# Another order for the opening and the plan of a two-block transformer kernel

## What was changed

The mask rows (`mk`) leave VectorE's list and become part of the fixed opening; clearing lane 1's `k_raw` goes to the opening's end; one of the three loads of each raw context part of lane 0 goes from SyncE's queue to ScalarE's; ScalarE issues a one-element exponential ahead of its list; three warm-up matmuls instead of five follow the head product. Some costs and start times in the plan are altered, and `BONUS` holds another set of ranks, windows and load times, so that the order of the steps on every engine and the number of later warm-up matmuls can differ throughout. The steps themselves stay.

```diff
-WARM_US, WARM_SHARE, WARM_MOST, WARM_FIRST, WARM_NEXT = 0.22, 0.6, 40, 7, 5
+WARM_US, WARM_SHARE, WARM_MOST, WARM_FIRST, WARM_NEXT = 0.22, 0.6, 40, 7, 3
...
-    ("tensor", "qp"): 0.87, ("scalar", "qp"): 0.72, ("vector", "qp"): 0.66,
-    ("scalar", "kt"): 0.72, ("vector", "ka"): 0.66, ("gpsimd", "ka"): 1.4,
+    ("tensor", "qp"): 0.87, ("scalar", "qp"): 0.77, ("vector", "qp"): 0.66,
+    ("scalar", "kt"): 0.8, ("vector", "ka"): 0.66, ("gpsimd", "ka"): 1.4,
...
-    ("vector", "m1"): 2.4, ("vector", "mk"): 0.8, ("vector", "turn"): 0.13,
+    ("vector", "m1"): 3.4, ("vector", "turn"): 0.13,
...
-FREE_AT = {"tensor": 5.2, "vector": 3.6, "scalar": 3.2, "gpsimd": 4.2, "sync": 4.0}
-LANDS = {("vector", ("mk", 0, 0)): 3.4, **{("tensor", ("qp", 0, 0, c)): 5.6 for c in range(PAIRS)},
-         **{("scalar", ("kt", 0, 0, c)): 7.2 if c else 5.0 for c in range(PAIRS)}}
+FREE_AT = {"tensor": 5.4, "vector": 7.0, "scalar": 4.6, "gpsimd": 4.8, "sync": 4.6}
+LANDS = {**{("tensor", ("qp", 0, 0, c)): 5.4 for c in range(PAIRS)},
+         **{("scalar", ("kt", 0, 0, c)): 8.2 if c else 6.8 for c in range(PAIRS)}}
...
-BONUS = {('window', 'tensor'): 0.1, ('window', 'vector'): 0.1, ('window', 'scalar'): 0.1, ('window', 'gpsimd'): 0.6,
-         ('window', 'sync'): 0.3, ('at', 'ctx1'): 5.6, ('at', 'x0'): 29.5, ('at', 'x1'): 30.8, ('at', 'w_out'): 12.7,
-         ('at', 'sides'): 27, ('at', 'xT1'): 4.9, ('at', 'rows0'): 16.5, ('at', 'ff1_00'): 21.9, ('at', 'ff1_01'): 22.1,
...
+BONUS = {('window', 'tensor'): 0.1, ('window', 'vector'): 0, ('window', 'scalar'): 0, ('window', 'gpsimd'): 0,
+         ('window', 'sync'): 0.6, ('at', 'ctx0'): 26.9, ('at', 'ctx1'): 21.5, ('at', 'x0'): 16.8, ('at', 'x1'): 44.3,
+         ('at', 'w_out'): 4.2, ('at', 'mask1'): 33.4, ('at', 'sides'): 28.2, ('at', 'xT1'): 0.6, ('at', 'ff1_00'): 28.4,
+         ('at', 'ff1_01'): 8.6,
...
-        first = ([(G, EARLIER[n])] if n in EARLIER else []) + ([(V, ("mk", 0, 0))] if n == "mask1" else [])
+        first = ([(G, EARLIER[n])] if n in EARLIER else [])
...
-    p.add(V, ("m1", 0, 0), "m1", [(G, ("load", "mask1", 0)), (V, ("mk", 0, 0))])
+    p.add(V, ("m1", 0, 0), "m1", [(G, ("load", "mask1", 0))])
...
-    p.add(V, ("mk", 0, 0), "mk")
...
-            p.add(Y, ("rows", l, s), "dma", scores_done if l else [(V, ("mk", 0, 0))], kb=ROWS_KB,
+            p.add(Y, ("rows", l, s), "dma", scores_done, kb=ROWS_KB,
...
             def _(sp):
                 sp.dma_start(consts[:], dram["consts"]).then_inc(landed["consts"], 16)
                 sp.wait_ge(raw_cleared, 1)
-                raw_pairs(0, 0, 1, "kraw0_first")
+                for r in (0, 1):
+                    sp.dma_start(*raw_pairs(r, 0, 1)).then_inc(landed["kraw0_first"], 16)
                 sp.wait_ge(raw_cleared, 2)
-                raw_pairs(0, 1, PAIRS, "kraw0")
+                for r in (0, 1):
+                    sp.dma_start(*raw_pairs(r, 1, PAIRS)).then_inc(landed["kraw0"], 16)
...
                 act.dma_start(mask0_raw, dram["mask0"].partition_broadcast(MAX_ROWS)).then_inc(landed["mask0"], 16)
+                act.wait_ge(raw_cleared, 1)
+                act.dma_start(*raw_pairs(2, 0, 1)).then_inc(landed["kraw0_first"], 16)
+                act.wait_ge(raw_cleared, 2)
+                act.dma_start(*raw_pairs(2, 1, PAIRS)).then_inc(landed["kraw0"], 16)
+
+                act.wait_ge(warm_ready, 1)
+                nc.scalar.activation(probs[:, 0, 0, 0, 0:1], warm_in[:, 0, 0:1], ACT.Exp)
...
                 nc.vector.memset(q0_w.rearrange("p c (x r) -> p c x r", r=PARTS)[:, :, :, R_ROWS:PARTS], 0.0)
-                nc.vector.memset(k_raw[:, 1], 0.0).then_inc(raw_cleared, 1)
                 dve.wait_ge(landed["consts"], 16)
                 nc.vector.tensor_reduce(less[:], ...).then_inc(less_ready, 1)
+                dve.wait_ge(landed["mask0"], 16)
+                nc.vector.tensor_scalar(rows[:, 0:LANES].rearrange("p s k -> p (s k)"), mask0_raw, 0.0, L0_MASKED,
+                                        ALU.is_equal, ALU.mult).then_inc(rows_ready, 1)
+                nc.vector.tensor_scalar(rows[:, ZEROS], mask0_raw[:, 0:S], 0.0, None, ALU.mult).then_inc(rows_ready, 1)
                 dve.wait_ge(heads_product, 1)
                 nc.vector.tensor_scalar(q0_w..., q0_from...).then_inc(q0_ready, 1)
+                nc.vector.memset(k_raw[:, 1], 0.0).then_inc(raw_cleared, 1)
...
-                    elif kind == "mk":
...
```

(11 more changed lines are left out.)

## What the kernel has to compute

```python
# block 0: cross attention of x on ctx, 16 heads of 16, per-head 16x16 weights
q, k, v = query.reshape(B,-1,16,16) @ wq, key.reshape(B,-1,16,16) @ wk, value.reshape(B,-1,16,16) @ wv
scores = where(mask0 == 0, -1e20, einsum('bqhd,bkhd->bhqk', q, k))
out = einsum('bhqk,bkhd->bqhd', softmax(scores / sqrt(256)), v).reshape(B, S, 256)
x = layernorm(out @ w_out + b_out + query, g1, beta1)
x = layernorm(relu(x @ w_ff1 + b_ff1) @ w_ff2 + b_ff2 + x, g2, beta2)
# block 1: pre-norm decoder block
h = layernorm(x); x = x + mha(h, h, h, mask1)      # mask1: 256 x 256
h = layernorm(x); x = x + mha(h, ctx, ctx, None)
h = layernorm(x); x = x + relu(h @ ff_w1 + ff_b1) @ ff_w2 + ff_b2
```

## The kernel as it stood

| | before |
|---|---|
| median of 3 runs | 226.27 us (225.74 to 227.33) |
| profiled execution, own time | 226.29 us |
| its span on the slowest core | 224.1 us (cores 220.3 to 224.1) |
| PE busy | 195.9 us, 87% |
| DVE busy | 154.2 us, 69% |
| ACT busy | 101.5 us, 45% |
| POOL busy | 72.3 us, 32% |
| chain that ended last | PE 56%, DVE 29%, ACT 4%, issue 3%, POOL 3%, DMA 2% |

### Its profile

The page is one execution under the profiler, slowest core; times in us unless marked ns, Lnnn a source line. Parts: engine busy times, 40 slices in busy tenths (PEclk is TensorE's granted clock), DMA queues, the critical chain, the costliest instruction groups (busy, mean ns, idle before and its releaser), DMA issues.

```text
span 224.1 us, 3901 instructions; the slowest of 8 cores (220.3 to 224.1 us)
## 1 busy us (share of the span) xinstructions
PE 195.9 (87%) x1560; PEld 135.2 (60%) x1561; DVE 154.2 (69%) x273; ACT 101.5 (45%) x161; POOL 72.3 (32%) x104
## 2 busy tenths in 40 slices
PE   8669558949969999888999998999788998999994
PEld 3225324525449899665866656677354554789993
DVE  7498967994894216787998877568997977641001
ACT  0756249845653624121325555640227767361210
POOL 4757453780575856342000114102100005040000
PEclk9988889995999999999999999999999999999999
DMA  4761250530271421052160500052321003100011
GB/s 115 237 184 60 82 178 18 190 108 3 73 263 31 173 81 50 0 203 81 45 239 6 167 10 3 3 185 105 140 99 48 3 7 110 80 0 3 0 47 47
DMA packets 7457, 19.47 MB, mean 87 GB/s; under 512 B 1164, under 2 KB 1564, under 8 KB 7088
## 3 DMA queue, kind: packets, MB, share of 16 engines
q0 software_dynamic: 2512, 10.69, 14.4%
q1 hardware_dynamic: 4632, 8.26, 10.5%
q10 hardware_dynamic: 296, 0.28, 0.4%
HBM read 12.02 MB, written 0.52 MB: 56 GB/s over the span
## 4 chain that ended last, share of the span: by engine, by line
PE 56%; DVE 29%; ACT 4%; issue 3%; POOL 3%; DMA 2%; SPq 1%; DVEq 0%; ACTq 0%; POOLq 0%
PE one_ps L1203 13%; PE one_ps L1357 9%; DVE m_tok L1088 9%; PE pair_ps L1397 7%; PE one_ps L1415 6%; PE pair_ps L1392 5%; PE one_ps L1339 5%; PE one_ps L1294 3%; PE one_ps L1209 3%; DVE hx L1190 3%; DVE nm_tok L1110 3%; DVE normal_t L1131 2%; ACT probs L978 2%; DVE pv_t L1120 2%; PE pair_ps L1209 1%
## 5 line engine op out<-in xcount | busy, mean ns | idle before, releaser
L1088 DVE TENSOR_REDUCE m_tok<-pair_ps 128x4 f32<-128x1024 f32 x48 | 56.8, 1214 | 6.8 <-PE pair_ps L1397 6.7
L978 ACT ACTIVATE probs<-pair_ps 128x1024 f32<-128x1024 f32 x48 | 47.1, 1020 | 28.2 <-PE pair_ps L1397 26.0
L1357 PE MATMUL one_ps<-ff_w,hid 128*128 128x256 f32 x128 | 29.4, 379 | 0.0
L1146 DVE TENSOR_TENSOR y<-one_ps,res 128x512 f32<-128x512 f32 x10 | 6.9, 691 | 31.2 <-PE one_ps L1357 23.7
L1203 PE MATMUL one_ps<-hT,ff_w 128*128 128x256 f32 x192 | 26.4, 292 | 1.2 <-DVE hT L1068 1.2
L1397 PE MATMUL pair_ps<-k_stack,q_stack 64*128 64x256 f32 x192 | 24.1, 338 | 3.4 <-DVE k_stack L1019 2.2
L1203 PEld LDWEIGHTS one_ps<-hT,ff_w 128*128 128x128 f32 x192 | 24.2, 189 | 2.7 <-issue 2.3
L1357 PEld LDWEIGHTS one_ps<-ff_w,hid 128*128 128x128 f32 x128 | 23.6, 190 | 2.9
L962 ACT ACTIVATE hid<-one_ps,col 128x256 f32<-128x256 f32 x32 | 13.4, 470 | 26.2 <-PE one_ps L1203 26.2
L1415 PE MATMUL one_ps<-probs,v_ones 128*32 128x256 f32 x384 | 25.0, 388 | 0.0
L1397 PEld LDWEIGHTS pair_ps<-k_stack,q_stack 64*128 64x128 f32 x192 | 15.9, 191 | 13.5 <-issue 5.4
(11 more groups left out here) (115 smaller groups left out, 294.3 us busy)
## 6 DMA issues: line engine op xcount, KB each, us to landing
q_stack<-qT SPq DMA_DIRECT2D x12, 256.0 KB, 2.5
ff_w<-in_ff POOLq DMA_DIRECT2D x4, 512.0 KB, 5.4
ff_w<-in_ff POOLq DMA_DIRECT2D x2, 1024.0 KB, 7.6
ff_w<-in_qkv POOLq DMA_DIRECT2D x2, 768.0 KB, 5.0
k_stack<-kT SPq DMA_DIRECT2D x6, 256.0 KB, 2.5
k_stack<-ctxT SPq DMA_DIRECT2D x6, 256.0 KB, 2.5
row<-in_rows POOLq DMA_DIRECT2D x2, 512.0 KB, 4.0
probs<-in_ctxT POOLq DMA_DIRECT2D x3, 256.0 KB, 4.7
```

The lines of the kernel that those rows point to most:

```text
L978: nc.scalar.activation(probs[:, UNIT["probs", key], kt].rearrange("p n s -> p (n s)"), pair_ps[:, UNIT["pair", step]].rearrange("p h k s - ...
L1088: nc.vector.tensor_reduce(found, pair_ps[:, UNIT["pair", step]], AX.X, ALU.max).then_inc(taken(step).sem, 1)
L1357: mm = nc.tensor.matmul(d[:, t], hid[:, k, P * t:P * t + P], ff2_w[:, l, k], start=(k == t == 0), stop=(k == NF - 1), skip_group_check=True)
```

## A guess before measuring

Bound by TensorE and VectorE in turns, but until layer 0's scores run by a chain of hops between engines. 226.3 less 3.8 (the 1.9 and about half of the 3.7) is 222.5 us, range 218.0 to 227.5.

## Measured

The kernel now needs 1.7% more time.

| | before | after |
|---|---|---|
| median of 4 runs each | 226.0 us (225.71 to 227.33) | 230.56 us (228.34 to 231.19) |
| ratio to the kernel before, 95% interval | | 1.0173 [1.0093, 1.0253] |
| profiled execution, own time | 226.29 us | 230.75 us |
| its span on the slowest core | 224.1 us (cores 220.3 to 224.1) | 228.6 us (cores 222.6 to 228.6) |

A forecast was written before the change was run, and what follows sets the result against it.

The forecast's parts named there:

- up to 5.6 us at the first score: Opening chain, layer 0: first queries about 1.9 us earlier plus up to 3.7 us from moving layer 1's first mask conversion.
- the one left unpriced: Everything behind the opening: the new rank list reorders it, and nothing in the profile prices that; no size given.
- The first query product 0.6 us earlier: Opening: three warm-up matmuls instead of five, and VectorE not clearing lane 1 first, start this product about 0.6 us earlier.
- The table load off the path: Opening, ScalarE: its 1.28 us table load, made during the wait for the constants, leaves the path of the first queries.
- The 4.5 us of mask work that would fall elsewhere: Layer 1's first mask conversion on VectorE: only moved, into a busy stretch; in the slower case among the row maxima.
- The way to the other side: Whole kernel: mask work, later lane 1 keys and idle TensorE take back the gain plus 3 us, about 229 us; chance 0.15.

## Looking back

### Why the prediction was wrong

The forecast was a gain: 222.5 us, because the opening would save up to 5.6 us at the first score and two thirds of that would last. The kernel went to 230.56 us. The step that failed was the one left unpriced: the new order of the steps behind the opening entered the sum at zero. With the new opening put alone into the old order the kernel took 226.09 us (ratio 1.0007 [0.9986, 1.0027]), so the opening is worth nothing there; with the new order behind the old opening it took 234.1 us (ratio 1.0392 [1.0354, 1.0431]), 8.3 us more than before. **The main cause of the loss is the new order**, with its load times and later warm-up matmuls, which were not tried apart. It acts in three places.

**The first place**, which sets the late cores apart, is at 20 to 31 us. The new order puts three of lane 1's keys behind ScalarE's wait for the folded output weight (3.94 us on the slowest core) and one load's gate, so that GpSimd adds to them in one run just when VectorE wants to negate the first row maxima. An instruction of 0.17 us then lasts 1.2 us on five cores and 3.47 us on three. Those three make their first exponential at 31.0 to 31.6 us, the others at 27.8 to 29.0, and they are the late ones at layer 0's end. Two swaps that make the keys and their additions first brought all first exponentials to 25.9 to 27.8 us and the time to 227.21 us (ratio to the kernel before 1.0016 [0.9981, 1.0051]), 3.3 us below the new kernel. The kernel before has such waits too (1.28 and 1.18 us for two instructions on its slowest core), and first exponentials at 29.1 to 32.6 us, so up to there the long negation takes away a gain on three cores and does not make them later than all cores before. Of the 4.4 us by which the slowest core is behind the median one at the end of layer 0, 2.1 are there at the first exponential.

The Trainium skill, page "SBUF — State Buffer", section "SBUF: two separate sides", says that VectorE and GpSimd share one pair of ports as an exclusive lock: a GpSimd instruction, or a VectorE instruction that uses the pair (one in a mode with two ports, or with two inputs in SBUF while GpSimd reads there), holds it to its end if it started first, and the other blocks. The trace agrees with the lock (a negation waits out an addition of 1.24 us) and goes further: on three cores it waits out three additions.

**The second place** is between the two sums of layer 0: 13.9 to 15.1 us on every core, where before it was 11.5 to 12.5, and with the two swaps still 13.9 to 15.1. Most of it can be read, though no run tried it. After (slowest core):

```profile
68.09 0.45 DVE L1141 STREAM_TRANSPOSE attn<-normal_t 128x256 f32<-128x256 f32 x1
...
68.59 1.77 PE L1206 MATMUL one_ps<-hT,ff_w 128*128 128x256 f32 x12
70.20 1.03 PE L1342 MATMUL one_ps<-o_w,attn 128*128 128x256 f32 x4
...
71.32 0.69 DVE L1149 TENSOR_TENSOR y<-one_ps,res 128x512 f32<-128x512 f32 x1 [2.79 <-PE one_ps L1342]
```

Before (its slowest core):

```profile
67.13 1.13 PE L1339 MATMUL one_ps<-o_w,attn 128*128 128x256 f32 x4 [0.63 <-DVE attn L1138]
...
68.36 0.69 DVE L1146 TENSOR_TENSOR y<-one_ps,res 128x512 f32<-128x512 f32 x1 [1.28 <-PE one_ps L1339]
```

The new order puts 1.77 us of a feed-forward product ahead of the last part of lane 1's output product, and the sum waits 2.7 to 2.8 us on all cores instead of 1.28.

**The third place** is layer 2. Its stretch takes 34.8 instead of 31.4 us on every core, and with the two swaps still 34.8 on seven cores (38.2 on the eighth, where the granted clock was 0.67 to 0.69 of full from 164 to 180 us, and 1.00 on another core). With the swaps the gains against the kernel before, by the medians of the cores, are 3.4 us up to layer 0's first sum, 1.7 us from its second sum to layer 1's last and 0.4 us at the end; they offset the 2.0 us of the second place and the 3.4 us of layer 2, which is why that kernel stands level with the one before and not ahead. The two traces show what the order changes in layer 2. After (slowest core):

```profile
148.29 1.93 PE L1418 MATMUL one_ps<-probs,v_ones 128*32 128x256 f32 x32
...
150.22 1.68 PE L1206 MATMUL one_ps<-hT,qkv_w 128*128 128x256 f32 x12
...
152.30 1.15 ACT L914 ACTIVATE ff_w<-ff_w 128x512 fp32r<-128x512 f32 x2 [2.55 <-DMA ff_w<-in_ff]
...
153.36 0.82 ACT L946 ACTIVATE qT<-one_ps,col 128x256 fp32r<-128x256 f32 x2
...
155.00 0.68 DVE L1149 TENSOR_TENSOR y<-one_ps,res 128x512 f32<-128x512 f32 x1
...
158.32 0.98 PE L1400 MATMUL pair_ps<-k_stack,q_stack 64*128 64x256 f32 x12
...
169.67 0.17 DVE L1110 TENSOR_SCALAR nm_tok<-m_tok 128x16 fp32r<-128x16 f32 x1
```

Before (its slowest core):

```profile
146.32 1.70 PE L1203 MATMUL one_ps<-hT,qkv_w 128*128 128x256 f32 x12
...
147.95 1.93 PE L1415 MATMUL one_ps<-probs,v_ones 128*32 128x256 f32 x32
148.06 0.84 ACT L940 ACTIVATE qT<-one_ps,col 128x256 fp32r<-128x256 f32 x2 [0.59 <-PE one_ps L1203]
...
153.45 0.69 DVE L1146 TENSOR_TENSOR y<-one_ps,res 128x512 f32<-128x512 f32 x1 [0.17 <-issue]
...
153.83 0.98 PE L1397 MATMUL pair_ps<-k_stack,q_stack 64*128 64x256 f32 x12 [0.48 <-DMA q_stack<-qT]
...
163.60 0.16 DVE L1107 TENSOR_SCALAR nm_tok<-m_tok 128x16 fp32r<-128x16 f32 x1
```

The query product now comes behind 1.93 us of value products, its evacuation behind a weight conversion, so layer 2's first score starts 3.3 us after the last sum instead of 0.4; VectorE makes six row maxima ahead of the first negation instead of five, and that comes 14.7 us after the sum instead of 10.2. Taking away the wait for the weight load alone left the stretch at 35.0 us (time 229.43 us). Putting the old order back from layer 1's last exponentials on brought it to 31.2 us, but lost 2.6 to 4.2 us just ahead of it, where the two orders meet (231.74 us in the better of two tries). So it is shown that the order makes the stretch longer, and left open how much of it can be had back alone.

Point by point, the rest of the forecast:

- The first query product 0.6 us earlier, from fewer warm-up matmuls and a later clearing: missed. It starts at 6.30 instead of 6.01 us. The two warm-up matmuls had not been what it waited for: before, it waited for VectorE's copy of the query and key weights' product, ready at 5.96 us behind the clearing. The clearing has left, but VectorE now stands until 5.07 us for the mask rows, which have been put ahead of that copy.
- The table load off the path: right. It runs at 3.63 to 4.91 us while ScalarE has nothing else to do. The first evacuation comes 0.99 us earlier, where 1.9 was forecast, the first point being the difference. The Trainium skill, page "ScalarE: Activation LUTs", section "What ACT_TABLE_LOAD costs", has about 1283 ns for the load itself; the trace agrees with 1.28 us in either kernel.
- Up to 5.6 us at the first score: mis-sized, it was 1.61 us. The mask conversion did leave, but the keys then waited 2.79 us for the copy of the mask rows. With the same opening and the old order of loads they were made at 9.74 us without waiting. The new order issues two other loads (row constants and the output weight) at 4.35 and 5.11 us, ahead of that copy at 5.51; that these delay it is argued from their order and was not tested.
- The 4.5 us of mask work that would fall elsewhere: mis-sized. At its new place it takes 2.3 us (46.33 to 48.63), and its last two instructions 0.17 and 0.16 us, where in the opening before the last of them took 1.16 us beside GpSimd's additions:

```profile
46.33 0.38 DVE L1040 CAST hid<-hid 128x512 f32<-128x512 uint8 x1
...
48.27 0.17 DVE L1048 TENSOR_SCALAR nan_col<-nan_col 128x2 f32<-128x2 f32 x1
48.47 0.16 DVE L1050 TENSOR_TENSOR nan_col<-nan_col 128x2 f32<-128x2 f32 x1
```

- The way to the other side, 229 us, from mask work among the row maxima, late keys of lane 1 and a reordered rest that idles TensorE: its time was near, in part by luck. The mask work did not matter. Lane 1's keys are complete at 27.1 to 31.1 us, not later than before (29.0 to 32.5); it was their additions in one run that hurt. TensorE's idle time on the slowest core did not grow (26.7 us against 28.2); the reordered rest cost by what it put ahead of the awaited products. The chance of 0.15 was low for this: the lists of some 600 steps had been exchanged, and only the first 16 us and one busy share had been read.

### What to carry to other kernels

When a change exchanges the order of the whole program, a gain read in the opening says nothing of the rest: give the reordering a spread of its own, on both sides. Compare cores by milestones, since a metric that takes the slowest core pays for every wait that only some cores meet. And when a tiny VectorE instruction takes microseconds, look at what GpSimd was running at that moment, before looking at VectorE.

### What the runs showed of the hardware

- A VectorE instruction of 0.17 us (SBUF to SBUF, 128x16) lasted 1.17 to 1.25 us beside a run of GpSimd additions on five cores and 3.47 to 3.48 us on three, with the same instructions and the same run of 3.7 us. Row maxima out of PSUM beside such runs kept their 1.2 us.
- How long it lasted went with when it started. In the profiles of the new kernel and of the four others with these three additions in one run, the negation that started 0.13 to 0.14 us behind the run's start took 1.17 us (9 cores), one at 1.27 to 1.28 us, as the second addition began, 1.24 to 1.26 us (12 cores), one at 0.27 to 0.28 us 3.46 to 3.48 us (16 cores) and, on a single core, 1.05 us; the two cores in between, at 0.20 and 0.86 us, took 1.10 and 0.45. Why is not known.
- On the slowest core of the new kernel the granted clock was 0.73 of full in 10 to 20 us and 0.76 in 20 to 30 us, on core 0 0.83 and 1.00, so it was in part at the lower of its two levels, 1.2 GHz; four matmuls of the output weight took 1.91 us on the one and 1.53 us on the other. The lower clock was there before the long negation, and it was there too, 0.68 to 0.77 in 10 to 20 us, on six cores of the kernel with the two swaps, without a long negation and without late first exponentials.
